# Weights loaded one by one and split between the first steps of a language-model tower

**Profile.** One profiled execution on the slowest core, in us unless ns is written; L12 is line 12 of the kernel. 1 busy time (PEld: TensorE's weight loads), 2 busy tenths in 40 slices (PEclk: granted clock), 3 DMA queues, 4 the chain that ended last, 5 costly groups with the idle time before them and its releaser, 6 DMA issues. The chain is left out here.

```text
span 3016.4 us, 90407 instructions
## 1 busy us (share of the span) xinstructions
PE 2905.2 (96%) x37582; PEld 1875.1 (62%) x37582; DVE 2336.0 (77%) x3949; ACT 1815.5 (60%) x3340; POOL 1947.9 (65%) x2137
## 2 busy tenths in 40 slices
PE   3999999999999999999999999999999999999985
PEld 1566666666666666666666666666666666666652
DVE  2678887788878788888788878778878788888774
ACT  2456666666656666656666655666655666665653
POOL 2666667666666666666666666666666676666661
PEclk8999999999999999999999999999999999999997
DMA  2012122222122222122221122221222221222211
GB/s 87 10 40 39 37 51 44 44 43 37 37 51 44 44 44 37 37 51 44 44 44 37 39 49 44 47 40 37 42 45 44 51 38 35 47 40 44 44 39 40
DMA packets 311385, 128.91 MB, mean 43 GB/s; under 512 B 283329, under 2 KB 302018, under 8 KB 310978
## 3 DMA queue, kind: packets, MB, share of 16 engines
q1 hardware_dynamic: 298690, 89.56, 15.7%
q0 software_dynamic: 12288, 33.57, 5.3%
HBM read 39.20 MB, written 16.78 MB: 19 GB/s over the span
## 5 line engine op out<-in xcount | busy, mean ns | idle before, releaser
L382 POOL TENSOR_TENSOR e_lo<-e_f,e_hi 128x1024 f16<-128x1024 f32 x256 | 545.4, 2130 | 21.9
L552 ACT ACTIVATE e_f<-scores 128x1024 f32<-128x1024 f32 x256 | 262.8, 1027 | 283.9 <-PE scores L837 270.0
L721 PE MATMUL ring<-xT_hi,w_hi 128*128 128x512 f16 x1024 | 389.1, 380 | 4.4 <-DVE k_lo L608 1.6
L721 PE MATMUL ring<-xT_lo,w_hi 128*128 128x512 f16 x1024 | 389.1, 380 | 0.0
L721 PE MATMUL ring<-xT_hi,w_lo 128*128 128x512 f16 x1024 | 388.9, 380 | 0.0
L483 ACT ACTIVATE q_hi<-ring,bias_qk 128x512 f16<-128x512 f32 x256 | 175.9, 687 | 352.1 <-PE ring L721 352.1
L368 POOL TENSOR_SCALAR_AFFINE_SELECT e_f<-e_f 128x1024 f32<-128x1024 f32 x256 | 281.3, 1099 | 144.4 <-ACT e_f L552 144.3
L702 DVE TENSOR_REDUCE neg_max<-scores 128x8 bf16<-128x1024 f32 x256 | 312.5, 1221 | 2.6 <-PE scores L865 1.9
L665 DVE TENSOR_REDUCE sum<-f 128x8 f32<-128x1024 f32 x256 | 309.6, 1209 | 4.8 <-ACT f L517 4.8
L687 DVE TENSOR_REDUCE neg_max<-scores 128x8 bf16<-128x1024 f32 x256 | 310.9, 1214 | 0.0
L608 DVE SCALAR_TENSOR_TENSOR q_lo<-ring,bias_qk,q_hi 128x512 f16<-128x512 f32 x256 | 191.9, 750 | 152.8 <-ACT q_hi L483 150.4
(11 more groups left out here) (149 smaller groups left out, 8571.1 us busy)
## 6 DMA issues: line engine op xcount, KB each, us to landing
out_dram<-y SPq DMA_DIRECT2D x32, 512.0 KB, 3.8
rows<-in_L_tok_weight_dram,idx POOLq DMA_INDIRECT x128
res<-in_L_tok_weight_dram,idx POOLq DMA_INDIRECT x128
qk2T<-qk SPq DMA_TRANSPOSE x128, 4.6
q_hi<-in_L_attn_Wq_dram SPq DMA_DIRECT2D x1, 1024.0 KB
q_lo<-in_L_attn_Wk_dram SPq DMA_DIRECT2D x1, 1024.0 KB
k_hi<-in_L_attn_Wv_dram SPq DMA_DIRECT2D x1, 1024.0 KB
k_lo<-in_L_attn_Wo_dram SPq DMA_DIRECT2D x1, 1024.0 KB
```

The source lines that it names most:

```text
L382: nc.gpsimd.tensor_tensor(e_lo[:, w % 2].rearrange("p b c n -> p (b c n)"), e_f[:, w % 2].rearrange("p b c n -> p (b c n)"), e_hi[:, w % 2 ...
L552: nc.scalar.activation(e_f[:, w % 2].rearrange("p b c n -> p b (c n)"), AB[:], ACT.Exp, scale=SCALE1).then_inc(e_exp, 1)
L721: ins = MM(dst, x, w, start=n == 0, stop=n == 3 * len(a) - 1, skip_group_check=True)
```

**Starting point.**

- time of the profiled execution: 3018.16 us, its span 3016.4 us
- TensorE (PE) busy: 2905.2 us, 96%
- VectorE (DVE) busy: 2336.0 us, 77%
- GpSimd (POOL) busy: 1947.9 us, 65%
- ScalarE (ACT) busy: 1815.5 us, 60%
- DMA, first 62 us: 6.44 MB, of which 5.53 MB on the queue of the weights
- a ScalarE copy of one 128x2048 weight, f32 to f16: 1.89 to 1.91 us
- a load of token indices, from issue to landing: 1.7 us

**Task.**

```python
h = weight[token_ids]                                 # 128 sequences of 128 tokens, rows of 256
h = h + attn(layernorm(h), Wq, bq, Wk, bk, Wv, bv, Wo, bo)
h = h + ffn(layernorm(h), Wq2, Wk2, Wv2, Wo2, Wff)

def attn(x, ...):                                     # 16 heads of 64, band of 64 keys
    q, k, v = x @ Wq + bq, x @ Wk + bk, x @ Wv + bv   # each 256 -> 1024
    p = softmax(where(band, q @ k.T / 8, -inf))
    return (p @ v) @ Wo + bo                          # 1024 -> 256

def ffn(x, ...):                                      # 16 heads of 16
    q, k, v = x @ Wq, x @ Wk, x @ Wv                  # each 256 -> 256
    s = softmax((q @ k.T) / 16)           # over the queries of each key
    z = l2norm((s.T @ v) @ Wo)
    return gelu(l2norm(z @ Wff))
```

**Change tried.** The token indices are loaded first, and behind them the weights, in the order in which they are used, each with a semaphore of its own or of its kind. They land in other buffers, those that the pipeline reaches late (`f`, `e_f`, `qk2T`, `y`, `z2`, `h2`). The biases bq, bk and bv are loaded as 24 rows of 128 and turned once by TensorE, where before they were loaded element by element into columns. GpSimd gathers the first rows after its first constants; the others follow the gathers. Wk and Wq are split ahead of the pipeline; Wv, Wo, Wo2 with Wo2 @ Wff, and the second layer's Wq, Wk, Wv are split at the ends of six steps of iterations -1 and 0, and the products that read them wait for them in their first group. Wo2.T, Wo2 @ Wff and `c_all` are made on TensorE ahead of the pipeline; `bo` is now added by a product of its own into the same sum.

```diff
+    SETUP = {(-1, 3): 1, (-1, 5): 2, (0, 1): 3, (0, 2): 4, (0, 3): 5, (0, 4): 6}
...
-        st_w1 = [flat32(x[:], "p c n -> p (c n)").rearrange("p (c n) -> p c n", c=DC) for x in (q_hi, q_lo, k_hi)]
-        st_wo = flat32(k_lo[:], "p c n -> p (c n)").rearrange("p (c n) -> p c n", c=HC)
-        in_hi = flat32(oT_hi[:], "p t c n -> p (t c n)")
-        in_lo = flat32(oT_lo[:], "p t c n -> p (t c n)")
-        st_w2 = [in_hi[:, i * 512:(i + 1) * 512].rearrange("p (c n) -> p c n", c=DC) for i in range(3)]
-        st_wo2 = in_hi[:, 1536:2048].rearrange("p (c n) -> p c n", c=DC)
-        st_wff, wo2T, st_wf = [in_lo[:, i * 512:(i + 1) * 512].rearrange("p (c n) -> p c n", c=DC) for i in range(3)]
+        early = f[:].rearrange("p t c m n -> p (t c m n)")
+        st_w1 = [x.rearrange("p (c n) -> p c n", c=DC) for x in
+                 (early[:, 0:2048], early[:, 2048:4096], e_f[:].rearrange("p w b c n -> p (w b c n)"))]
+        st_wo = flat32(qk2T[:], "p t w h n -> p (t w h n)").rearrange("p (c n) -> p c n", c=HC)
+        st_w2 = [y[:, 0:2], y[:, 2:4], z2[:, 0:2]]
+        st_wo2 = z2[:, 2:4]
+        st_wff, wo2T, st_wf = h2[:, 1, 0:2], h2[:, 1, 2:4], square
+        b_rows = x2[0:3 * HC, 0, 0:P]
...
-        w_in = sem("w_in")
-        w_split = sem("w_split")
-        w_tmp = sem("w_tmp")
-        w_ps = sem("w_ps")
-        w_bias = sem("w_bias")
+        w1_in = [sem(f"w1_in{i}") for i in range(3)]
+        wo_in = sem("wo_in")
...
+        w1_high = sem("w1_high")
+        w1_ok = sem("w1_ok")
...
         @block.sync
         def _(sp):
-            for i, w in enumerate((wq, wk, wv)):
-                sp.dma_start(st_w1[i], w.rearrange("(c p) n -> p c n", p=P)).then_inc(w_in, 16)
-            sp.dma_start(st_wo, wo.rearrange("(c p) n -> p c n", p=P)).then_inc(w_in, 16)
-            for i, w in enumerate((wq2, wk2, wv2)):
-                sp.dma_start(st_w2[i], w.rearrange("(c p) n -> p c n", p=P)).then_inc(w_in, 16)
-            sp.dma_start(st_wo2, wo2.rearrange("(c p) n -> p c n", p=P)).then_inc(w_in, 16)
-            sp.dma_start(st_wff, wff.rearrange("(c p) n -> p c n", p=P)).then_inc(w_in, 16)
-            with nc.allow_non_contiguous_dma(reason="biases, once"):
-                for i, b in enumerate((bq, bk)):
-                    sp.dma_start(bias_qk[:, i, :], b.rearrange("(c p) -> p c", p=P)).then_inc(w_in, 16)
-                sp.dma_start(bv_col[:], bv.rearrange("(c p) -> p c", p=P)).then_inc(w_in, 16)
-            sp.dma_start(bo_row[:], bo.rearrange("(a n) -> a n", a=1)).then_inc(w_in, 16)
-
-            sp.wait_ge(qk2_zero, 1)
+            def load_weights():
+                def w_rows(w):
+                    return w.rearrange("(c p) n -> p c n", p=P)
+
+                sp.dma_start(st_w1[1], w_rows(wk)).then_inc(w1_in[1], 16)
+                sp.dma_start(st_wo2, w_rows(wo2)).then_inc(wo2_in, 16)
+                sp.dma_start(st_wff, w_rows(wff)).then_inc(wff_in, 16)
+                for i, b in enumerate((bq, bk, bv)):
+                    sp.dma_start(b_rows[i * HC:(i + 1) * HC], b.rearrange("(c p) -> c p", p=P)).then_inc(b_in, 16)
+                sp.dma_start(st_w1[0], w_rows(wq)).then_inc(w1_in[0], 16)
+                sp.dma_start(bo_row, bo.rearrange("(a n) -> a n", a=1)).then_inc(bo_in, 16)
+                sp.dma_start(st_wo, w_rows(wo)).then_inc(wo_in, 16)
+                sp.dma_start(st_w1[2], w_rows(wv)).then_inc(w1_in[2], 16)
+                for i, w in enumerate((wq2, wk2, wv2)):
+                    sp.dma_start(st_w2[i], w_rows(w)).then_inc(w2_in, 16)
+                sp.wait_ge(qk2_zero, 1)
...
                         sp.dma_start(idx[:], tok[:, bass.ds(it * T + T, T)]).then_inc(idx_in, 16)
+                        if it == -1:
+                            load_weights()
...
-            nc.gpsimd.memset(ones_row[:], 1.0).then_inc(consts, 1)
-            nc.gpsimd.memset(v2n[:], 0.0).then_inc(consts, 1)
-            nc.gpsimd.memset(v_lo[:, :, :, HD:VW], 0.0).then_inc(consts, 1)
-            nc.gpsimd.memset(v_hi[:, :, :, HD:HD + 1], 1.0).then_inc(consts, 1)
-            nc.gpsimd.memset(v_hi[:, :, :, HD + 1:VW], 0.0).then_inc(consts, 1)
-            nc.gpsimd.memset(qk2[:], 0.0).then_inc(qk2_zero, 1)
+            pool.wait_ge(consts, 2)
+
+            def other_constants():
+                nc.gpsimd.memset(ones_row[:], 1.0).then_inc(consts, 1)
+                nc.gpsimd.memset(v2n[:], 0.0).then_inc(consts, 1)
+                nc.gpsimd.memset(v_lo[:, :, :, HD:VW], 0.0).then_inc(consts, 1)
+                nc.gpsimd.memset(v_hi[:, :, :, HD:HD + 1], 1.0).then_inc(consts, 1)
+                nc.gpsimd.memset(v_hi[:, :, :, HD + 1:VW], 0.0).then_inc(consts, 1)
+                nc.gpsimd.memset(qk2[:], 0.0).then_inc(qk2_zero, 1)
...
                                 in_offset=bass.IndirectOffsetOnAxis(ap=idx[:, t:t + 1], axis=0)).then_inc(gathered, 16)
+                        if it == -1:
+                            other_constants()
...
                         pool.wait_ge(gathered2, count(it, 16 * T, d, 16 * T))
+                        pool.sem_inc(pool_past, 1)
+                        pool.wait_ge(c_ok, 1)
                         nc.gpsimd.tensor_tensor(res1[:, t], res1[:, t], c_all[:], ALU.add).then_inc(res1_ok, 1)
...
-            pool.wait_ge(w_bias, 5)
             iterations(nc.gpsimd, iteration)
...
         @block.scalar
         def _(act):
-            act.wait_ge(w_in, 16 * 13)
-            for i in range(3):
-                nc.scalar.activation(w1_hi[:, i], st_w1[i], ACT.Copy, scale=WS).then_inc(w_tmp, 1)
-            nc.scalar.activation(wo_hi[:], st_wo, ACT.Copy, scale=WS).then_inc(w_tmp, 1)
-            for i in range(3):
-                nc.scalar.activation(w2_hi[:, i], st_w2[i], ACT.Copy, scale=WS).then_inc(w_tmp, 1)
-            nc.scalar.activation(wf_hi[:, :, 0:D], st_wo2, ACT.Copy, scale=WS).then_inc(w_tmp, 1)
-            nc.scalar.activation(bias_qk[:], bias_qk[:], ACT.Copy, scale=WS).then_inc(w_bias, 1)
-            act.wait_ge(w_ps, 3)
-            for c in range(DC):
-                nc.scalar.activation(st_wf[:, c], RG[:, c, 0:D], ACT.Copy).then_inc(w_bias, 1)
-            act.wait_ge(w_bias, 3)
-            nc.scalar.activation(wf_hi[:, :, D:2 * D], st_wf, ACT.Copy, scale=WS).then_inc(w_tmp, 1)
+            def highs(n):
+
+                if n == 0:
+                    act.wait_ge(w1_in[1], 16)
+                    nc.scalar.activation(w1_hi[:, 1], st_w1[1], ACT.Copy, scale=WS).then_inc(w1_high, 1)
+                    act.wait_ge(wo2T_ps, 1)
+                    nc.scalar.activation(wo2T, AB[:, :, 0:D], ACT.Copy).then_inc(wo2T_ok, 1)
+                    act.wait_ge(b_ps, 1)
+                    nc.scalar.activation(bias_qk[:].rearrange("p w c -> p (w c)"), EF[:, 1, 0:2 * HC], ACT.Copy,
+                                         scale=WS).then_inc(bqk_ok, 1)
+                    nc.scalar.activation(bv_col[:], EF[:, 1, 2 * HC:3 * HC], ACT.Copy).then_inc(bv_ok, 1)
+                    act.wait_ge(w1_in[0], 16)
+                    nc.scalar.activation(w1_hi[:, 0], st_w1[0], ACT.Copy, scale=WS).then_inc(w1_high, 1)
+                elif n == 1:
+                    act.wait_ge(w1_in[2], 16)
+                    nc.scalar.activation(w1_hi[:, 2], st_w1[2], ACT.Copy, scale=WS).then_inc(w1_high, 1)
+                elif n == 2:
+                    act.wait_ge(wo_in, 16)
+                    nc.scalar.activation(wo_hi[:], st_wo, ACT.Copy, scale=WS).then_inc(wo_high, 1)
+                elif n == 3:
+                    nc.scalar.activation(wf_hi[:, :, 0:D], st_wo2, ACT.Copy, scale=WS).then_inc(wf_high, 1)
+                    act.wait_ge(wf_ps, 1)
+                    nc.scalar.activation(st_wf[:].rearrange("p c n -> p (c n)"), EF[:, 0], ACT.Copy).then_inc(wf_f, 1)
+                    act.wait_ge(wf_f, 1)
+                    nc.scalar.activation(wf_hi[:, :, D:2 * D], st_wf[:], ACT.Copy, scale=WS).then_inc(wf_high, 1)
+                else:
+                    act.wait_ge(w2_in, 48)
+                    nc.scalar.activation(w2_hi[:, n - 4], st_w2[n - 4], ACT.Copy, scale=WS).then_inc(w2_high, 1)
...
                     if s == 2 and -1 in live:
                         normed(it, -1, 2)
                         normed(it, -1, 3)
-
+                    if (it, s) in SETUP:
+                        highs(SETUP[it, s])
+
+            highs(0)
             iterations(nc.scalar, iteration)
 
...
         @block.vector
         def _(dve):
-            for n, (lo, st, hi) in enumerate(
-                    [(w1_lo[:, i], st_w1[i], w1_hi[:, i]) for i in range(3)] + [(wo_lo[:], st_wo, wo_hi[:])]
-                    + [(w2_lo[:, i], st_w2[i], w2_hi[:, i]) for i in range(3)]
-                    + [(wf_lo[:, :, 0:D], st_wo2, wf_hi[:, :, 0:D])]):
-                dve.wait_ge(w_tmp, n + 1)
-                nc.vector.scalar_tensor_tensor(out=lo, in0=st, scalar=WS, in1=hi, op0=ALU.mult,
```

(144 more changed lines are left out.)

**Outcome.** The edit saved 0.78% of the run time.

The changed kernel takes 2995.75 us in the median (2994.57 to 2998.09, four runs), the kernel before 3018.47 us in the same comparison: a ratio of 0.9922, 95% interval 0.9911 to 0.9934, so 22.7 us less. The profiled execution took 2996.39 us, its span is 2994.6 us. Lines of the page of the changed kernel: busy time of each engine, then busy tenths and granted clock in 40 slices.

A forecast was written before the change was run, and what follows sets the result against it. The prediction took TensorE to bound the kernel once its pipeline is full: 3018.6 us, less 34 us for an earlier first product, plus 3.5 us given back while filling, makes 2988 us, range 2981 to 2997.

The forecast's parts named there:

- the time ahead of the first real product: Before the pipeline is full: the change acts only there, bringing the first product from 58.58 to 24.5 us, 34 us earlier.
- what the first norm waited for: At the start: gathers, put at 13 to 15 us, and VectorE's two rests of weights, 13 to 16 us.
- the lead comes off the whole: Steady loop: left alone but for one more GpSimd wait, so the 34 us won ahead of the first product shorten the total.
- The extra wait in GpSimd's loop: Steady loop: one more wait on GpSimd, claimed to be long met; no time was charged for it.
- The first product, expected at 24.5 us: End of the start: norm at 15.5 us plus 9.0 us from norm to first product, 34 us earlier than before.
- the gather: At the start: four gathers from first issue to norm, 6.8 us before, put at 13 to 15 us with DMA contention.
- the sum: Whole kernel: 3018.6 us, less 34 us at the first product, plus 3.5 us given back, makes 2988 us.
- what the late splits give back: First two iterations: about 8 us of added VectorE work and as much of ScalarE, mostly hidden; 3.5 us charged.
- the prediction's own way to the other side: Filling stage: late splits hold the PSUM ring, gathers wait for all weights, stalls take the whole saving, leaving 3020 us.
- the strongest rival: Filling stage: three 3.4 us half-clock windows cost the time; moving splits would leave 2994 to 2998 us; no chance given.

**Why the prediction was right in kind and 8 us too good.**

**The main cause of the gain: the first token rows no longer wait for the weights' whole preparation.** The prediction put the gain in the time ahead of the first real product, and all of it in what the first norm waited for. That held. Before, the first gather waited 33.9 us for the folded bias row and was issued at 42.74 us, and the first product came at 58.58 us; after, these are 6.29 and 26.39 us, a lead of 32.2 us. It takes both halves of the change. With the early gather alone put into the old kernel, the gather was out by 14 us but the norm still started at 44.0 us, behind all weight splits and the copy into the bias row on VectorE, and the kernel took 3012.1 us (3020.3 us without that change in the same comparison); the changed one, which also leaves only Wk and Wq to split ahead of the norm and starts each as its load lands, took 2995.8 us.

**That the lead comes off the whole, once the pipeline is full: right.** The lead is 21.9 us at the start of iteration 1 and 21.7 us in iteration 18, and the time fell by 22.7 us. The extra wait in GpSimd's loop costs nothing that these traces show.

**The first product, expected at 24.5 us, came at 26.4 us: the gather was too short in the sum by about 2 us.** The norm was put at 15.5 us and started at 17.8; from there to the first product it was 8.6 us, where the sum has 9.0. Two things slowed the gather. The weights on the DMA engines: from the issue of the last gather its rows took 5.8 us, and 2.8 us when half of the weights were held back until they were in. And VectorE's rest of Wk: the third gather's issue took GpSimd 2.67 us instead of 0.95. In the old kernel with the early gather, where VectorE is idle at that time, all three later issues took 0.95 us. VectorE's rest ran from 8.64 to 10.93 us, and the issue that had begun at 9.08 ended at 11.75; a later one, begun at 27.73 beside the rest of Wv, took 2.84 us. The Trainium skill (SBUF — State Buffer, Who interferes with whom) puts the stall of a GpSimd-issued DMA beside a VectorE operation down to GpSimd being starved of time on the port pair that the two share. It names VectorE's 2-port modes for it and says that `tensor_tensor` was not seen to do it. The trace agrees that a VectorE operation can hold up the issue, but here that operation is a `scalar_tensor_tensor` with two SBUF inputs, which the page does not name as stalling a DMA.

**The step that failed is what the late splits give back: 3.5 us in the sum, 10.3 us measured** from the first product to the end of iteration 0 (a lead of 32.2 us down to 21.9). The prediction argued from shares of busy time: TensorE 9.46 of 10 us and VectorE 3.75, so that about 8 us of added VectorE work would mostly hide. That was read from the wrong stretch, the plain products of iteration -1 (60 to 70 us of the old kernel), and the 9.46 us are themselves swollen: the granted clock is 0.84 there, since its first 3.3 us ran at half clock. Even in that iteration a split was not free. The low part of Wo, 2.29 us, stood on VectorE ahead of the operation that frees a PSUM bank for TensorE, and TensorE waited 3.7 us for that one, where it had waited 1.6; that is where, by the traces, the 1.8 us between first product and first maximum went. This is the prediction's own way to the other side, splits that hold the ring of banks, at a small size. Four of the six split groups stand in iteration 0, where each step hangs on a chain through VectorE: scores, their maximum, scores less the maximum, exponential. The split stood in VectorE's queue right ahead of the next maximum, and a maximum that starts late starts the whole chain late, however idle VectorE is over the step. Steps 1, 3 and 4 of that iteration, all at full clock, grew from 8.17, 8.28 and 7.87 us to 10.54, 9.72 and 9.72 us, 5.7 us together.

Two runs show that it is the place. With the four late groups moved to steps 5 to 7 of iteration -1, steps 1 to 7 of iteration 0 were as long as in the old kernel to 0.01 us, and the kernel took 2987.6 us, 8.2 us less. The time that had been predicted, 2988 us, is that of this placement: 32.4 us are won there by the first product and 3.1 given back. With VectorE's part of them left in iteration 0 but queued behind the next maximum, steps 1 and 4 were back at 8.17 and 7.86 us, step 3 at 8.74 us, and the kernel took 2991.3 us. There step 2 grew to 12.98 us, 3.0 of it (an estimate) by a stretch at half clock, so for the largest group, now in that step, the one trace shows no gain.

**Each late split was also longer than in the sum.** A rest (the low part of a split) of a 128x512 weight was taken at 0.7 us. In steps 3 and 4 it took 1.67 and 1.93 us, since GpSimd's difference `e_lo` was running, and ended some 0.55 us behind it both times. By the same page and section of the Trainium skill a VectorE instruction with two SBUF inputs contends with a GpSimd instruction that reads SBUF, and not with one that only writes it; by that page's Summary: rules for kernel authors the one that issues second waits until the first has finished. The trace agrees with both: `e_lo`, which came first, kept its 2.12 to 2.13 us, and Wq's rest took 2.29 us, as ever, beside GpSimd's memsets (12.72 to 15.01 us). Steps 3 and 4 grew by 1.4 and 1.9 us, which is near the lengthened times and not near 0.7.

**The clock was the strongest rival, and it is a smaller part.** In the changed kernel TensorE's clock fell to its lower level, 1.2 GHz, for 3.4 us each at 41.6, 68.9 and 99.6 us, when TensorE had work; in the old kernel its one long stretch, 20.5 us, lay mostly in idle time ahead of the first product, and its last 4.7 us behind it. Step 5 of iteration 0 has no split: with a stretch it took 9.40 us, without one, in another run with the same splits, 7.86 us. In that run step 4, with its split, took 10.76 us with a stretch, and 9.72 us in the changed kernel without. So one stretch costs 1.0 to 1.5 us. Step 5 lost 1.5 us by it, and step 2, with a split and a stretch, lost 1.8 us, of which 1.0 to 1.8 are the clock's. The stretch at 41.6 us explains nothing of the 1.8 us between first product and first maximum, since the old kernel spent more time at half clock in the same piece, 4.7 us against 3.4. By those prices, an estimate, some 2.5 to 3.3 us of the 10.3 are the clock's. The mean clock says the same: among executions with a mean of 0.992 the changed kernel took 2996.4 us and the one with the splits in iteration -1 2987.2 to 2988.8 us.

What stays open is whether the clock fell in those places because the splits had thinned out TensorE's work. It fell each time right after a gap: TensorE was busy for 1.17 of the 4.9 us ahead of 41.6, 0.59 of the 3.4 us ahead of 68.9 and 0.49 of the 3.1 us ahead of 99.6 us, and in the last two VectorE was busy for 3.13 and 3.10 us, with a split and what stands behind it. With the splits moved ahead there was no such stretch in iteration 0, which fits too; but each kernel has only one trace. If it is so, the stretches belong to the splits' price as well.

**What to carry to other kernels.**

- Preparation that is moved into a pipeline is priced by the queue it joins, not by the engine's share of busy time: look which instruction of the critical chain comes next in that engine's queue, and put the added work behind it, or into a stage in which the chain doesn't pass through the engine.
- When a wait at the start is removed, ask what the next wait on the same result is. Here the gather's 33.9 us hid the queue of splits on VectorE: removing the wait alone brought 8.2 us, with the splits moved too it was 22.7.
- A VectorE operation with two SBUF operands beside a GpSimd operation that reads SBUF should be counted at the time that GpSimd still needs plus a little (0.55 us here), not at its own length.

**What the runs showed of the hardware that was not expected.**

- A GpSimd-issued gather, the first of a group aside, takes 0.95 us to issue, and 2.0 to 2.8 us when VectorE is in the middle of a 128x2048 rest with two SBUF inputs; in all seven cases in four traces its issue ended 0.82 to 0.83 us after VectorE's operation. An issue that had begun before the rest kept its 0.94 us (12.05 us in the changed kernel).
- A VectorE rest of 128x512 takes 0.69 us alone and 0.85, 1.67, 1.93 and 2.62 us behind GpSimd's `e_lo`. The cost is not shared out: it ended 0.54 to 0.55 us behind GpSimd's operation each time. The 1.21 us maximum, which reads PSUM, was never longer than 1.23 us.
- With the weights behind it still on the same DMA engines, the rows of a gather took 5.8 us from its last issue, and 2.8 us when those loads (2.9 MB by their shapes) were held back.
